# Linear attention's opening in a decoder layer: batches normalised in parts of 1, 3, 4, 4, 4, K and V of batch 0 ahead of Q, the later batches turned one at a time

**Trace summary.** How to read it: one execution, slowest core, us unless ns; L and a number is a source line. 1 busy time by engine, 2 the same in 40 slices (tenths; PEclk the granted TensorE clock), 3 DMA queues, 4 the chain that set the end, 5 groups by cost and what they waited for, 6 DMA issues and landing times.

```text
span 1658.0 us, 26685 instructions
## 1 busy us (share of the span) xinstructions
PE 1572.7 (95%) x9822; PEld 1246.2 (75%) x9822; DVE 831.5 (50%) x1778; ACT 596.8 (36%) x1139; POOL 471.2 (28%) x318
## 2 busy tenths in 40 slices
PE   5999999999999999999999699999999888999997
PEld 3777887778877788777887577777777666788886
DVE  5433333333333333333334766565655488677766
ACT  3321222211212121111222255555555578544443
POOL 1800303003003030030120544334432233455444
PEclk9999999999999999999999789999999789999999
DMA  4110100101001001010000100000000000000001
GB/s 159 52 51 1 52 1 1 52 1 52 1 2 51 1 1 51 2 58 1 1 1 1 42 6 9 8 7 5 8 5 3 13 10 8 1 1 26 1 26 51
DMA packets 35282, 34.05 MB, mean 21 GB/s; under 512 B 12115, under 2 KB 27490, under 8 KB 35174
## 3 DMA queue, kind: packets, MB, share of 16 engines
q1 hardware_dynamic: 35174, 32.60, 6.1%
HBM read 27.87 MB, written 4.19 MB: 19 GB/s over the span
## 4 chain that ended last, share of the span: by engine, by line
PE 85%; DVE 6%; issue 3%; ACT 3%; POOL 1%; DMA 0%; DVEq 0%; POOLq 0%; ACTq 0%
PE c_ps_g L1793 8%; PE a_kv_ps L51 7%; PE a_kv_ps L52 7%; PE a_kv_ps L50 7%; PE c_ps_y L1809 6%; PE a_num_ps L376 5%; PE a_q_ps L50 4%; PE a_q_ps L51 4%; PE a_q_ps L52 4%; PE a_last_ps L51 4%; PE a_last_ps L50 4%; PE a_last_ps L52 3%; PE a_kvm_ps L367 3%; PE b_ps_x L50 2%; PE b_ps_s L753 2%
## 5 line engine op out<-in xcount | busy, mean ns | idle before, releaser
L474 DVE COPY a_kv_diag<-a_kvm_ps 64x130 f32<-64x130 f32 x256 | 74.3, 290 | 482.2 <-PE a_kvm_ps L367 480.4
L1871 DVE SCALAR_TENSOR_TENSOR c_acc<-c_ps_g,c_gu_s,c_acc 128x512 f32<-128x512 f32 x264 | 191.6, 748 | 65.0 <-ACT c_acc L1845 33.9
L298 ACT ACTIVATE a_k_rows<-a_kv_ps 128x256 f32<-128x256 f32 x128 | 49.0, 383 | 426.0 <-PE a_kv_ps L52 426.0
L1071 DVE TENSOR_REDUCE b_row_max<-b_ps_l 128x8 f32<-128x1024 f32 x64 | 77.9, 1218 | 79.3 <-PE b_ps_l L769 79.3
L496 DVE TENSOR_TENSOR x<-x,a_last_ps 128x512 f32<-128x512 f32 x128 | 87.9, 687 | 56.5 <-PE a_last_ps L52 56.4
L268 POOL TENSOR_TENSOR a_odd<-raw,ones 128x1024 fp32r<-128x1024 f32 (+1 forms) x12 | 29.2, 2463 | 279.4 <-PE a_last_ps L52 276.9
L316 ACT ACTIVATE a_q_cols<-a_q_ps 128x512 f32<-128x512 f32 x64 | 38.1, 597 | 186.3 <-PE a_q_ps L52 186.3
L50 PE MATMUL a_kv_ps<-even,a_h_colsh 128*128 128x512 f32 x256 | 102.1, 399 | 0.0
L51 PE MATMUL a_kv_ps<-even,a_h_colsh 128*128 128x512 f32 x256 | 101.8, 398 | 0.0
L52 PE MATMUL a_kv_ps<-even,a_h_colsl 128*128 128x512 f32 x256 | 101.8, 398 | 0.0
L51 PE MATMUL a_kv_ps<-a_odd,a_h_colsh 128*128 128x512 f32 x256 | 99.8, 390 | 0.0
(11 more groups left out here) (382 smaller groups left out, 4006.4 us busy)
## 6 DMA issues: line engine op xcount, KB each, us to landing
x<-in_x SPq DMA_DIRECT2D x4, 1024.0 KB, 11.3
raw<-in_L_attn_Wq SPq DMA_DIRECT2D x8, 512.0 KB, 3.8
raw<-in_L_attn_Wk SPq DMA_DIRECT2D x8, 512.0 KB, 4.8
raw<-in_L_attn_Wv SPq DMA_DIRECT2D x8, 512.0 KB, 6.1
raw<-in_L_attn_Wo SPq DMA_DIRECT2D x8, 512.0 KB, 7.1
out_x<-x SPq DMA_DIRECT2D x3, 1024.0 KB, 4.3
normed<-in_ctx SPq DMA_DIRECT2D x16, 128.0 KB, 2.0
raw<-in_L_xattn_Wq SPq DMA_DIRECT2D x1, 1024.0 KB, 5.2
```

The source lines that it names most:

```text
L474: ins = dve.tensor_copy(kv_diag[p][at, :, AUG * e:AUG * (e + 1)], kvm_ps[at, 0:PAIRS * AUG].rearrange("p (j e) -> p j e", j=PAIRS))
L1071: dve.tensor_reduce(self.row_max[:, :, 4 * c:4 * c + 4], self.ps_l[:, :, :].rearrange("p (r i) k -> p r i k", r=2), AX_X, ALU.max).then_in ...
L1871: dve.scalar_tensor_tensor(acc, self.psum("group", n, q), self.gu_s[:, a, n % self.C, k:k + 1], acc, ALU.mult, ALU.add).then_inc(self.summ ...
```

**Old kernel.**

| what | value |
|---|---|
| median of 3 runs | 1659.41 us (1654.31 to 1659.55) |
| the profiled execution: its time, its span | 1659.97 us, 1658.0 us |
| TensorE matmul busy | 1572.7 us (95%) |
| VectorE, ScalarE, GpSimd busy | 831.5 us (50%), 596.8 us (36%), 471.2 us (28%) |
| TensorE on the chain that ended last | 85% |

**Computes.**

```python
def _L0_attn_ref(hidden_states, Wq, Wk, Wv, Wo, bo):
    q = relu(proj(Wq)); k = relu(proj(Wk)); v = proj(Wv)     # 512 -> 32 heads x 64
    kv = einsum('bhsd,bhse->bhde', k, v)
    qkv = einsum('bhsd,bhde->bhse', q, kv)
    normalizer = clip(einsum('bhsd,bhd->bhs', q, k.sum(axis=2)), 1e-06, None)[..., None]
    out = (qkv / normalizer).transpose(0, 2, 1, 3).reshape(b, s, INNER)
    return out @ Wo + bo
x = x + _L0_attn_ref(_layernorm(x), Wq, Wk, Wv, Wo, bo)
x = x + _L0_xattn_ref(_layernorm(x), ctx, ...)                # cross attention, not touched
x = x + _L0_ffn_ref(_layernorm(x), ...)                       # feed-forward, not touched
```

**Change tried.** LayerNorm's parts now start at batches 0, 1, 4, 8 and 12, and its steps are separate functions for one batch. Two batches are turned in front of the steps; then comes KV of batch 0, whose weights are split in two halves (features 0 to 255, then 256 to 511), turn 2, KV 1, turn 3, KV 2, and only then Q of batches 0 to 3. Batch 4 is turned in step 2, 5 and 6 in step 3, and batch s + 3 in step s from step 4 to 12. All turns use the banks of Q (`q_ps`). Q of block 1, 2 and 3 is projected in steps 5, 9 and 13 instead of 4, 8 and 12. The loads are ordered x 0, x 1 to 3, K, V, Q, x 4 to 7, O, x 8 to 11, x 12 to 15. GpSimd adds the bias in fours between the powers, the last four behind its first weight split.

```diff
-    ln_ps = [t[:, :, :].rearrange("p h (k t) -> p h k t", k=KT) for t in (q_ps, last_ps, last_ps, last_ps)]
+    ln_ps = q_ps[:, :, :].rearrange("p h (k t) -> p h k t", k=KT)
...
-    ln = LayerNorm(sb, sem, "ln_", x, stats, h_cols, ident, minus_half, normed)
+    ln = LayerNorm(sb, sem, "ln_", x, stats, h_cols, ident, minus_half, normed, (0, 1, 4, 8, 12))
...
+    TURNS = {2: (4,), 3: (5, 6), **{b - 3: (b,) for b in range(7, NB)}}
+    q_step = lambda blk: 4 * blk + 1 if blk else 2
...
     def _(sp):
         load_x(0)
-        load_qkv(0, first_q_in, first_kv_in)
         load_x(1)
+        load_w(wkv_raw[:, :, 0, :], Wk, 0, first_kv_in)
+        load_w(wkv_raw[:, :, 1, :], Wv, 0, first_kv_in)
+        load_w(wq_raw[:, :, :], Wq, 0, first_q_in)
         load_x(2)
+        load_o(0, first_o_in)
         load_x(3)
-        load_o(0, first_o_in)
+        load_x(4)
...
     def _(act):
-        act.wait_ge(first_q_in, 16)
-        first_high(0)
-        ln.scalar(act, 0, ln_ps[0])
-        act.wait_ge(first_kv_in, 32)
-        first_high(1)
+        ln.high(act, 0, ln_ps)
+        act.wait_ge(first_kv_in, 32)
+        first_high(0)
+        ln.normalise(act, 1)
+        first_high(1)
+        ln.high(act, 1, ln_ps)
+        ln.normalise(act, 2)
+        act.wait_ge(first_q_in, 16)
+        first_high(2)
+        ln.normalise(act, 3)
+        ln.high(act, 2, ln_ps)
...
     def _(pe):
-        ln.tensor(pe, 0, ln_ps[0])
-        pe.wait_ge(ln.lo_done, 4)
+        for b in range(2):
+            ln.turn(pe, b, ln_ps)
...
-        def project_kv(n, s):
+        def project_kv(n, s, first=False):
             w, tok = wkv[s // NB], s % NB * P
             pe.wait_ge(kv_copied, done(n - 2))
+            if first:
+                pe.wait_ge(first_lo, 1)
             for k in range(KT):
+                if first and k == 2:
+                    pe.wait_ge(weights_ready, done(0))
...
+        def first_steps():
+            for s in range(NB):
+                turns = TURNS.get(s, ())
+                pe.wait_ge(ln.lo_done, s + 1)
+                project_kv(s, s, s == 0)
+                if s < 2:
+                    ln.turn(pe, s + 2, ln_ps)
+                if s == q_step(s // 4):
+                    pe.wait_ge(ln.lo_done, s // 4 * 4 + 4)
+                    pe.wait_ge(weights_ready, done(1))
+                    project_q(0, s // 4 * 4)
+                if len(turns) > 1:
+                    ln.turn(pe, turns[0], ln_ps)
+                if s >= 1:
+                    k_by_v(s - 1, (s - 1) % 2)
+                if s >= 2:
+                    numerator(s - 2, s - 2, (s - 2) // 4 + 1)
+                if s >= 3:
+                    turn_o(s - 3, (s - 3) % 2)
+                if s >= 4:
+                    pe.wait_ge(weights_ready, done(2))
+                    project_o(s - 4, (s - 4) % 2, wo[0])
+                if turns:
+                    pe.wait_ge(q_copied, done(turns[-1] // 4 * 2 - 1))
+                    ln.turn(pe, turns[-1], ln_ps)
...
     def _(dve):
         measure(0)
-        first_low(0)
-        ln.vector(dve, 0, ln_ps[0], normalise=True)
-        first_low(1)
+        ln.normalise_first(dve)
         measure(1)
+        ln.low(dve, 0, ln_ps)
+        ln.factors(dve, 1)
+        first_low(0, first_lo)
+        first_low(1, weights_ready)
+        ln.low(dve, 1, ln_ps)
+        first_low(2, weights_ready)
+        ln.low(dve, 2, ln_ps)
+        measure(2)
+        ln.low(dve, 3, ln_ps)
+        ln.factors(dve, 2)
...
+        def first_steps():
+            for s in range(NB):
+                turns = TURNS.get(s, ())
+                if s >= 1:
+                    place_kv(s - 1, (s - 1) % 2)
+                if len(turns) > 1:
+                    ln.low(dve, turns[0], ln_ps)
+                if s >= 2:
+                    divide(s - 2, s % 2)
+                if s == 3:
+                    first_low(3, weights_ready)
+                if s >= 3:
+                    low_o(s - 3, (s - 3) % 2)
+                if s >= 4:
+                    dve.wait_ge(bias_added, s - 3)
+                    add_y(s - 4, s - 4)
+                if turns:
+                    ln.low(dve, turns[-1], ln_ps)
+                if s in (3, 6):
+                    measure(s // 3 + 2)
+                if s in (4, 7):
+                    ln.factors(dve, s // 3 + 2)
```

More of the change, by code:

```diff
@@ L55, with __init__ @@
 class LayerNorm:
-    def __init__(self, sb, sem, tag, x, stats, cols, ident, minus_half, normed=None):
+    def __init__(self, sb, sem, tag, x, stats, cols, ident, minus_half, normed=None, starts=(0, 4, 8, 12)):
         self.x, self.stats, self.cols, self.ident, self.minus_half = x, stats, cols, ident, minus_half
@@ L65, in __init__ @@
         self.kt = features // P
+        self.parts = [slice(a, b) for a, b in zip(starts, starts[1:] + (batches,))]
         self.mean_var = sb(tag + "mean_var", [P, batches, 2], F32)
@@ L79, in __init__, with part_of, statistics, variances @@
         self.lo_done = sem(tag + "lo_done")
-    def statistics(self, dve, q):
-        for b in range(4 * q, 4 * q + 4):
+    def part_of(self, b):
+        return [p.start <= b < p.stop for p in self.parts].index(True)
+    def statistics(self, dve, i):
+        for b in range(self.parts[i].start, self.parts[i].stop):
             dve.bn_stats(self.stats[:, b, :], self.x[:, b, :]).then_inc(self.stats_done, 1)
-    def variances(self, dve, q):
-        for b in range(4 * q, 4 * q + 4):
+    def variances(self, dve, i):
+        at = self.parts[i]
+        for b in range(at.start, at.stop):
@@ L87, in variances @@
             dve.bn_aggr(self.mean_var[:, b, :], self.stats[:, b, :]).then_inc(self.mean_done, 1)
[L88 to L123, removed]
+        dve.wait_ge(self.mean_done, at.stop)
@@ new lines, in variances, with pool, factors @@
+        dve.tensor_scalar(self.var_eps[:, at], self.mean_var[:, at, 1], EPS_LN, None, ALU.add).then_inc(self.var_done, 1)
+    def pool(self, pool, i):
+        at = self.parts[i]
+        pool.wait_ge(self.var_done, i + 1)
+        pool.tensor_tensor(self.rstd[:, at], self.var_eps[:, at], self.minus_half[:, :].to_broadcast([P, at.stop - at.start]),
+                           ALU.pow).then_inc(self.rstd_done, 1)
+    def factors(self, dve, i):
+        at = self.parts[i]
+        dve.wait_ge(self.rstd_done, i + 1)
@@ L124, in factors, with normalise_first @@
         dve.scalar_tensor_tensor(self.shift[:, at], self.mean_var[:, at, 0], -1.0, self.rstd[:, at], ALU.mult,
                                  ALU.mult).then_inc(self.shift_done, 1)
[L127 to L140, removed]
+    def normalise_first(self, dve):
+        dve.wait_ge(self.rstd_done, 1)
+        dve.tensor_scalar(self.normed[:, 0, :], self.x[:, 0, :], self.mean_var[:, 0, 0:1], self.rstd[:, 0:1], ALU.subtract,
+                          ALU.mult).then_inc(self.norm_done, 1)
@@ new lines, in normalise, with turn @@
+    def normalise(self, act, b):
+        act.wait_ge(self.shift_done, self.part_of(b))
+        if b >= 2:
+            act.wait_ge(self.turned, b - 1)
+        act.activation(self.normed[:, b % 2, :], self.x[:, b, :], ACT.Identity, bias=self.shift[:, b:b + 1],
+                       scale=self.rstd[:, b:b + 1]).then_inc(self.norm_done, 1)
+    def turn(self, pe, b, psum):
+        pe.wait_ge(self.norm_done, b + 1)
+        if b >= 2:
+            pe.wait_ge(self.lo_done, b - 1)
+        for k in range(self.kt):
+            mm = pe.transpose(psum[:, b % 2, k, :], self.normed[:, b % 2, k * P:(k + 1) * P], self.ident[:, :])
+        mm.then_inc(self.turned, 1)
@@ new lines, in high, with low @@
+    def high(self, act, b, psum):
+        act.wait_ge(self.turned, b + 1)
+        act.activation(self.cols[0][:, :, b * P:(b + 1) * P], psum[:, b % 2, :, :], ACT.Copy).then_inc(self.hi_done, 1)
+    def low(self, dve, b, psum):
+        at = slice(None), slice(None), slice(b * P, (b + 1) * P)
+        dve.wait_ge(self.hi_done, b + 1)
+        dve.tensor_tensor(self.cols[1][at], psum[:, b % 2, :, :], self.cols[0].bitcast(F32)[at],
+                          ALU.subtract).then_inc(self.lo_done, 1)
@@ L188, in linear_attention @@
     turn_ps, y_ps = last_ps[:, 0, :], last_ps[:, 1, :]
-    ln_ps = [t[:, :, :].rearrange("p h (k t) -> p h k t", k=KT) for t in (q_ps, last_ps, last_ps, last_ps)]
+    ln_ps = q_ps[:, :, :].rearrange("p h (k t) -> p h k t", k=KT)
     num_heads = num_ps[:, 0:HG * AUG].rearrange("p (h e) -> p h e", h=HG)
-    ln = LayerNorm(sb, sem, "ln_", x, stats, h_cols, ident, minus_half, normed)
-    x_in = [sem(f"x_in{q}") for q in range(4)]
+    ln = LayerNorm(sb, sem, "ln_", x, stats, h_cols, ident, minus_half, normed, (0, 1, 4, 8, 12))
+    x_in = [sem(f"x_in{i}") for i in range(len(ln.parts))]
     bias_in, raw_in = sem("bias_in"), sem("raw_in")
     first_q_in, first_kv_in, first_o_in = sem("first_q_in"), sem("first_kv_in"), sem("first_o_in")
-    first_hi = sem("first_hi")
+    first_hi, first_lo = sem("first_hi"), sem("first_lo")
```

(157 more changed lines are left out.)

**Predicted.** TensorE was taken to set the time, often idle in the first 55 us. First KV matmul at 15 us plus 27 us work gives 42 against 55.2 us; less 1.5 us waits, net saving 12 us: 1647.5 us, range 1642 to 1654.

**After the run.** The edit saved 1.1% of the run time.

The changed kernel takes 1637.79 us as the median of 7 runs (1634.89 to 1645.55). The kernel before, run beside it, took 1656.3 us (7 runs, 1654.31 to 1659.77). The ratio is 0.9893, with a 95% interval of 0.9868 to 0.9919: about 18 us faster, where 12 us were forecast. The forecast set out from 1659.41 us, the median of 3 earlier runs, so some 3 us of the 9.7 us between 1647.5 and 1637.79 us belong to the starting point and not to the change.

The account below looks back on a forecast made before the run.

Parts of the forecast that it names:

- 12 us were forecast: Whole kernel: net saving 12 us, 0.7%, giving 1647.5 us; faster by over 0.3% was given 0.87.
- whatever comes off the opening comes off the end: TensorE is busy without a break from 60 us on, so time saved in the first 55 us shortens the total.
- between projections the copy and subtraction of a turned batch are covered: Single turns sit between other matmuls, so the following projection covers the copy and subtraction behind each.
- The forecast's way to a loss: Each of 11 turns inside the steps waits 1.3 us for ScalarE and VectorE: cost 14 us, about 1662 us; slower 0.04.
- the statistics held TensorE: The 2.49 us statistics at 40.27 us in the kernel before would no longer hold TensorE.
- the size of the sum: Opening up to KV of the fourth batch: 42 us against 55.2 us, less 1.5 us for waits; net saving 12 us.
- the price of a turn: Opening's dense work: 14 turns x 0.63 us = 8.8 us on TensorE.
- the first KV matmul at 15 us: First projection, before at about 20.2 us: about 2 + 1.9 + 2.2 us less, some given back by the weight split.
- 27 us of work from there: After the first KV matmul: 14.4 us matmuls, 2.3 us slow matmuls, 8.8 us turns, 1.5 us K by V and numerator.
- short waits: TensorE waits at turns two and three and at the first Q copy: 1.5 us taken off the saving.
- a dozen: The first dozen matmuls run slow, at 0.43 us instead of 0.24 us: some 2.3 us in the sum.

**Why the forecast had the direction and the mechanism, but too small a gain.**

**The main cause.** Step 16, the second group's first matmul, starts 17.9 us earlier, at 123.41 instead of 141.32 us. Turning the later batches one at a time, and not four in a row, is the larger share: with the old opening and single turns step 16 starts at 129.94 us, 11.4 us earlier than before. That share includes Q's banks for every turn, the later steps of Q and the new places of the statistics and the bias, which came along. The new opening gives the other 6.5 us, of which the division of the first load and its statistics into one and three batches is 3.9 us (loaded and measured as four, step 16 came at 127.33 us). The remaining 2.6 us belong to Q behind K and V, the order of loads and the halved weight split together, which were not separated.

**Right: whatever comes off the opening comes off the end.** From step 16 to the first turn of the context the two kernels take 763.2 and 763.7 us, so all but about half a microsecond of the gain lasts through linear attention. TensorE is busy for all of 60 to 160 us in both, and for over 99% of the time from there to 830 us.

**Right: between projections the copy and subtraction of a turned batch are covered.** The forecast's way to a loss was that every turn inside the steps (it counted 11; steps 2 to 12 hold 12) would make TensorE wait 1.3 us for ScalarE and VectorE. Once projections run, TensorE waits 0.7 us in all. With the new opening kept and the turns put back in rows of four, they wait: step 16 came 6.2 us later, at 129.62 us, with 4.5 us of waits for VectorE's subtractions alone.

**Right: the statistics held TensorE.** With rows of four and the statistics ahead of the subtractions of two rows, step 16 came at 137.32 us, 3.9 us later for each such row. In the kernel before one row was held by statistics, at 40 us, and in the 5 us behind its last turns the mean granted clock was 0.66 (window, length, busy us of PE, PEld, DVE, ACT, POOL, clock, DMA share, GB/s):

```profile
45.00:50.00 5.00, 5.00 (x24) 3.77 (x22) 1.43 (x3) 1.25 (x3) 5.00 (x5) 0.66 0.01 3
```

If both prices, of the rows and of the statistics, hold for the kernel before, 6.2 and 3.9 us make 10.1 of the 11.4 us of the single turns. That they add up was not shown. By the trace before, the price of the statistics is rather 2.6 us: the third turn of that row waited 2.2 us, some 1.1 us more than in rows of four without statistics ahead, and eight matmuls behind it took 0.43 instead of 0.24 us each. So 1.3 to 2.6 us of the single turns' share stay open.

**Wrong: the size of the sum, above all the price of a turn.** The forecast had the first KV matmul at 15 us and 27 us of work from there, plus 1.5 us of short waits, up to the point that the kernel before reaches at 55.2 us. From that point to step 16 the kernel before takes 141.32 - 55.23 = 86.1 us, so by this reckoning the changed kernel stands there at 123.41 - 86.09 = 37.3 us, not at 43.5 us. Four terms were too high; the sizes are estimates from rows, and no run isolates them:

- A turned batch was taken at 0.63 us, which the chain before shows for turns that stood alone behind a wait. Between other matmuls the chain after shows 0.44 us. Over 14 turns that is up to 2.7 us. This is the largest term.
- The first KV matmul came at 12.91 us rather than 15 us: 2.1 us. The forecast took a shorter load, shorter statistics and two dropped turns off the path that starts with x, took nothing off for the power -0.5 on GpSimd, and gave some time back for the split of the weights. The first power took 0.57 us instead of 1.93 us, and the path now starts with V, which arrived at 10.3 us. ScalarE's first half of the split stands on it with 1.06 us, but put the normalising of batch 1 back by only some 0.25 us, from 11.04 to 11.29 us.
- The short waits were put at 1.5 us, at turns two and three and at Q's first copy. They were 0.7 us, at the first numerator and at one later turn: 0.8 us.
- About 8 matmuls ran at 0.43 us (12.9 to 16.4 us), not a dozen: some 0.8 us at 0.19 us each.

These make 6.4 us, against 6.2 us missing; one turn, at 36.79 us, did wait and took 0.63 us, so the turns are nearer to 2.5 us.

**Not foreseen, and outside the change: cross attention varies by itself.** From the first turn of the context to the first feed-forward matmul of the loop, 446.3 us passed in the profiled execution before and 441.5 us in the one after. In the four other kernels, where nothing of it was altered either, it was 439.1 us (turns in rows of four), 446.7 us (statistics ahead of those rows), 443.1 us (first four batches loaded and measured together) and 445.4 us (old opening). The longer ones go with a lower mean granted clock in this stretch: 0.92 at 439.1 us, 0.91 at 441.5 and 443.1 us, 0.90 at 445.4 us and above. This is why the profiled executions differ by 22 us where the opening differs by 17.9 us. It may also be why runs of the changed kernel alone range over 10.7 us; their stages were not compared. What sets the clock's dips there was not tried.

**The power on GpSimd beside VectorE.** In the kernel before, the first power for four batches took 1.93 us, while VectorE subtracted one weight tile from another; with four batches measured but no such subtraction beside it, it took 1.03 us, and for one batch in the changed kernel 0.57 us. With the old opening put back and the subtraction beside it again, it took 1.93 us again. The Trainium skill, "SBUF — State Buffer", section "SBUF: two separate sides", says that VectorE instructions with two SBUF inputs and GpSimd instructions that read SBUF hold one port pair exclusively, each for its whole duration. The three durations for four batches agree with that. The change drops this meeting as well, since the first subtraction of weights now starts behind both powers.

**What to carry to other kernels.**

Time a small piece of work by a row in which it stands where the change will put it: a turn that waited stands in the chain with 0.63 us, one between projections with 0.44 us, and the second is what it occupies there. Work whose result goes through two other engines before its bank is free belongs singly behind long work, not in a row, and nothing long should stand ahead of it in the queue of the engine that frees the bank. Where an unrelated stage varies by 7 us from one execution to another, compare a milestone in the timeline rather than whole times.

**What the runs showed of the hardware that was not expected.**

A turn of 128x512 (four transposes) occupies TensorE for 0.44 us between projections, 0.63 us behind a wait, and 1.11 us in the opening. The profile's clock column reads 1.00 in the opening, although matmuls follow one another there at 0.43 us. In the kernel before they do so at 46 to 48 us too, and there the column reads 0.50, the lower of the clock's two levels, 1.2 GHz. So the clock was probably at that level in the opening; no row shows it. The Trainium skill, "TensorE: Matmul & The Clock Gate", section "Part 4: PE-mode transpose", gives about 275 ns for a 128x128 transpose of bf16 inside a kernel. One instruction agrees in this trace, with f32: a median of 272 ns in the changed kernel. Yet the four of a batch overlap and cost 110 ns each, and it is that number that goes into a sum.

Behind rows whose turns waited at most 1.1 us the granted clock stayed at 1.00; in the 5 us in which a turn ended a wait of 4.0 us it was 0.68, and in that row it was 0.50 in each single microsecond from 42 to 45 us. So the statistics in that place cost twice, 4.8 us by the waits and 2.3 us by the clock for two rows.
